# One low part per late row made on GpSimd, no whole blocks behind the first row, another row order and opening

## The edit

Behind the first row no block is whole any more. The fourth late block of each row (`POOL_LOW`) is split too, but its low halves are made by GpSimd, with a semaphore of their own; GpSimd's transfers for the landings are put in its order by slot between them, and the last row's result is stored from the queue of SyncE. The late rows come in another order (`ROWS`), and landings are at least 16 slots apart, not 14, with their stages placed anew. In the opening x comes in five pieces (2, 2, 4, 4 and 4 blocks of columns) instead of four of 4, the later ones just ahead of the loads of blocks 4, 6 and 8.

```diff
--- before.py
+++ after.py
@@ -84,7 +84,9 @@
 OWN = [[n % NB for n, (g, _, _) in JOBS.items() if g is None and n // NB == i] for i in range(NB)]
 LOADED = [n for n, (g, _, _) in JOBS.items() if g is not None]
-LATE = [(r, b) for r in range(NB) for b in range(NB) if (r, b) not in EARLY]
+ROWS = (0, 1, 2, 3, 4, 7, 6, 5, 13, 9, 15, 11, 12, 10, 14, 8)
+LATE = [(i, b) for i, r in enumerate(ROWS) for b in range(NB) if (r, b) not in EARLY]
 def accumulator(g):
@@ -115,16 +117,20 @@
 NS = 3
 HALVES = (slice(0, T // 2), slice(T // 2, T))
-WHOLE = (4,)
+WHOLE = ()
+POOL_LOW = (3,)
 SPLIT = [m for m, (r, b) in enumerate(LATE) if r > 0 and late_row(r).index(b) not in WHOLE]
+BY_POOL = [m for m in SPLIT if late_row(LATE[m][0]).index(LATE[m][1]) in POOL_LOW]
 ROW_ENDS = [max(m for m, (q, _) in enumerate(LATE) if q == r) for r in range(NB)]
-LAND_VECTOR = (4, 9, 10, 12, 14, 16, 16, 17, 20, 21)
-LAND_SCALAR = (9, 12, 13, 19)
-LAND_APART = 14
+LAND_VECTOR = (4, 9, 10, 12, 14, 15, 16, 17, 21, 21)
+LAND_SCALAR = (9, 13, 15, 20)
+LAND_POOL = (5, 19, 22)
+LAND_APART = 16
 LAND_FROM = [2 * ROW_ENDS[0]]
 for r in range(1, NB):
     LAND_FROM.append(max(2 * ROW_ENDS[r], LAND_FROM[-1] + LAND_APART))
@@ -132,6 +138,10 @@
 LAND_TENSOR = 2
 assert all(LAND_FROM[r] + LAND_TENSOR <= 2 * ROW_ENDS[r + 1] for r in range(NB - 1))
 SLOTS = LAND_FROM[-1] + max(LAND_VECTOR)
+X_PIECES = (0, 2, 4, 8, 12, 16)
+X_AHEAD = {4: 2, 6: 3, 8: 4}
 PRE_LINKS = 8
 LIFT_LINKS = 26
...
@@ -289,6 +301,12 @@
             return (half_done, j + 1) if half == 0 else late_count(SPLIT[j])
+        def low_count(m, half):
+            if m in BY_POOL:
+                return pool_lo_ready, 2 * BY_POOL.index(m) + half + 1
+            return lo_ready, 2 * [n for n in SPLIT if n not in BY_POOL].index(m) + half + 1
         def late_loaded(m):
             return ((NB * NB + m) // NA + 1) * 16
@@ -305,19 +323,21 @@
                 k = (i * NB + b) % NA
                 sp.dma_start(pair[k][:, :, :], adj[i, b]).then_inc(adj_loaded[k], 16)
+            def columns(i):
+                cols = slice(X_PIECES[i] * BLK, X_PIECES[i + 1] * BLK)
+                sp.dma_start(x_col[:, cols], x_cols[:, cols]).then_inc(xcol_loaded[i], 16)
             load(0, 0)
             for dst, src in ((w0_sb, w0), (b0_sb, b0), (b1_sb, b1)):
                 sp.dma_start(dst, src).then_inc(small_loaded, 16)
+            columns(0)
             load(0, 1)
-            for i in range(4):
-                cols = slice(i * N // 4, (i + 1) * N // 4)
-                sp.dma_start(x_col[:, cols], x_cols[:, cols]).then_inc(xcol_loaded[i], 16)
-                if i == 0:
-                    for dst, src in ((w1_sb, w1), (w1c_sb[:, 0:P], w1_cols), (eye_sb[:, :], eye),
-                                     (center_sb[:, :], center)):
-                        sp.dma_start(dst, src).then_inc(eye_loaded, 16)
-                if i < 2:
-                    load(0, i + 2)
+            load(0, 2)
+            for dst, src in ((w1_sb, w1), (w1c_sb[:, 0:P], w1_cols), (eye_sb[:, :], eye), (center_sb[:, :], center)):
+                sp.dma_start(dst, src).then_inc(eye_loaded, 16)
+            columns(1)
+            load(0, 3)
             def freed(n):
@@ -328,6 +348,8 @@
             for j, n in enumerate(LOADED):
                 before.setdefault(min(n + 2, NB * NB - 1), []).append((j, *JOBS[n][1:]))
             for n in range(4, NB * NB):
+                if n in X_AHEAD:
+                    columns(X_AHEAD[n])
                 for j, r, b in before.get(n, []):
                     if j >= NO:
                         sp.wait_ge(other_done, j - NO + 1)
@@ -341,7 +363,10 @@
                 else:
                     sem_, value = late_count(m - NA)
                     sp.wait_ge(sem_, value)
-                sp.dma_start(pair[(NB * NB + m) % NA][:, :, :], adj[r, b]).then_inc(adj_loaded[(NB * NB + m) % NA], 16)
+                sp.dma_start(pair[(NB * NB + m) % NA][:, :, :], adj[ROWS[r], b]).then_inc(adj_loaded[(NB * NB + m) % NA], 16)
+            sp.wait_ge(y_ready, NB)
+            sp.dma_start(out_blocks[ROWS[NB - 1]], row[:, :, :]).then_inc(last_stored, 16)
+            sp.wait_ge(last_stored, 16)
         @block.gpsimd
@@ -374,24 +399,41 @@
                     f += 1
                 if n % NB == 5:
                     store_x1(n // NB - 1)
-            pool.dma_start(x_in[:, :, :], x1_dram[0]).then_inc(y_xin_loaded, 16)
+            pool.dma_start(x_in[:, :, :], x1_dram[ROWS[0]]).then_inc(y_xin_loaded, 16)
             pool.wait_ge(part_stored, len(FLUSHES) * 16)
             def load_sums(i):
-                pool.dma_start(part[:, i % 2, :], part_dram[i]).then_inc(part_loaded[i % 2], 16)
+                pool.dma_start(part[:, i % 2, :], part_dram[ROWS[i]]).then_inc(part_loaded[i % 2], 16)
             load_sums(0)
             load_sums(1)
-            for i in range(NB):
-                if i + 2 < NB:
+            def low(m, u):
+                j = SPLIT.index(m)
+                pool.wait_ge(hi_ready, 2 * j + u + 1)
+                pool.tensor_tensor(pair_lo[j % NS][:, HALVES[u], :], pair[(NB * NB + m) % NA][:, HALVES[u], :],
+                                   pair_hi[j % NS][:, HALVES[u], :].bitcast(f32),
+                                   ALU.subtract).then_inc(pool_lo_ready, 1)
+            def move(i, stage):
+                if stage == 0 and i + 2 < NB:
                     pool.wait_ge(y_o_ready, i + 1)
                     load_sums(i + 2)
-                if i + 1 < NB:
+                if stage == 1 and i + 1 < NB:
                     pool.wait_ge(y_sum_ready, i + 1)
-                    pool.dma_start(x_in[:, :, :], x1_dram[i + 1]).then_inc(y_xin_loaded, 16)
-                pool.wait_ge(y_ready, i + 1)
-                pool.dma_start(out_blocks[i], row[:, :, :]).then_inc(out_stored, 16)
-            pool.wait_ge(out_stored, NB * 16)
+                    pool.dma_start(x_in[:, :, :], x1_dram[ROWS[i + 1]]).then_inc(y_xin_loaded, 16)
+                if stage == 2 and i + 1 < NB:
+                    pool.wait_ge(y_ready, i + 1)
+                    pool.dma_start(out_blocks[ROWS[i]], row[:, :, :]).then_inc(out_stored, 16)
+            for slot in range(SLOTS + 3):
+                if slot // 2 in BY_POOL:
+                    low(slot // 2, slot % 2)
+                for i, stage in due(slot, LAND_POOL):
+                    move(i, stage)
+            pool.wait_ge(out_stored, (NB - 1) * 16)
         @block.scalar
@@ -854,7 +896,7 @@
             state["base"], state["count"] = PRE_LINKS + NB * LIFT_LINKS, 0
             for slot in range(SLOTS + 1):
-                if slot // 2 in SPLIT:
+                if slot // 2 in SPLIT and slot // 2 not in BY_POOL:
                     split(slot // 2, slot % 2)
                 for r, stage in due(slot, LAND_VECTOR):
                     land(r, stage)
@@ -879,8 +921,8 @@
             def messages(b):
-                if b % 4 == 0:
-                    pe.wait_ge(xcol_loaded[b // 4], 16)
+                if b in X_PIECES:
+                    pe.wait_ge(xcol_loaded[X_PIECES.index(b)], 16)
                 if b >= 2:
                     pe.wait_ge(msg_ready, b - 1)
                 for t in range(T):
@@ -972,7 +1014,7 @@
                     pe.wait_ge(tan_lo_ready, b + 1)
                     for t in range(T):
                         if t % (T // 2) == 0:
-                            pe.wait_ge(lo_ready, 2 * j + t // (T // 2) + 1)
+                            pe.wait_ge(*low_count(m, t // (T // 2)))
                         hi, lo = tan_hi[:, b, t, :], tan_lo[:, b, t, :]
                         pair_h, pair_l = pair_hi[j % NS][:, t, :], pair_lo[j % NS][:, t, :]
```

More of the change, by code:

```diff
@@ L203, in gnn_kernel @@
         eye_loaded = sem("eye_loaded")
-        xcol_loaded = [sem(f"xcol_loaded{i}") for i in range(4)]
+        xcol_loaded = [sem(f"xcol_loaded{i}") for i in range(len(X_PIECES) - 1)]
         adj_loaded = [sem(f"adj_loaded{i}") for i in range(NA)]
@@ L211, in gnn_kernel @@
         out_stored = sem("out_stored")
+        last_stored = sem("last_stored")
         bias_sq = sem("bias_sq")
@@ L232, in gnn_kernel @@
         lo_ready = sem("lo_ready")
+        pool_lo_ready = sem("pool_lo_ready")
         half_done = sem("half_done")
```

## The program it belongs to

```python
# layer 0
msg = x @ W0 + B0
sens = exp(-(1.0 / adj - 1.0) ** 2 / (2.0 * 0.25))
weights = where(adj < 1.0, sens, 0.0)
x = layernorm(x + weights @ msg)
# layer 1 (hyperbolic)
h = proj(mobius_matvec(weight, x, 1.0), 1.0)
h = proj(mobius_add(h, proj(expmap0(bias, 1.0), 1.0), 1.0), 1.0)
x_tangent = logmap0(h, 1.0)
support_t = adj @ x_tangent
h = proj(expmap0(support_t, 1.0), 1.0)
xt = relu(logmap0(h, 1.0))
x = layernorm(x + proj(expmap0(xt, 1.0), 1.0))
```

## The kernel as it stood

| | |
|---|---|
| median of 3 runs | 1851.17 us (1849.61 to 1851.56) |
| profiled execution, its own time | 1851.06 us |
| its span | 1849.2 us |
| TensorE (PE) busy | 1752.8 us, 95% |
| VectorE (DVE) busy | 1716.4 us, 93% |
| ScalarE (ACT) busy | 1686.0 us, 91% |
| GpSimd (POOL) busy | 70.4 us, 4% |
| mean HBM traffic | 277 GB/s |

### One profiled run, no edit

How to read it: one execution, slowest core, us unless ns; L and a number is a source line. 1 busy time by engine, 2 the same in 40 slices (tenths; PEclk the granted TensorE clock), 3 DMA queues, 4 the chain that set the end, 5 groups by cost and what they waited for, 6 DMA issues and landing times.

```text
span 1849.2 us, 14879 instructions
## 1 busy us (share of the span) xinstructions
PE 1752.8 (95%) x4925; PEld 902.7 (49%) x4925; DVE 1716.4 (93%) x2225; ACT 1686.0 (91%) x1409; POOL 70.4 (4%) x120
## 2 busy tenths in 40 slices
PE   5877999999999999999999999999999999999996
PEld 3433434343444444444444444444444577767774
DVE  6999999999999999999999999999999699999998
ACT  8999999999999999999999999999998477677774
POOL 0000000000000000000000000000000000000000
PEclk8998999999999999999999999999999999999998
DMA  7555777787778886768676766656665899999993
GB/s 310 205 181 219 287 272 294 268 298 255 287 248 309 284 293 243 268 247 288 224 273 203 273 256 244 233 219 230 224 233 205 322 388 404 399 364 393 406 399 149
DMA packets 77741, 513.15 MB, mean 277 GB/s; under 512 B 9312, under 2 KB 10208, under 8 KB 18912
## 3 DMA queue, kind: packets, MB, share of 16 engines
q1 hardware_dynamic: 67104, 481.78, 69.3%
q0 software_dynamic: 10560, 30.42, 5.7%
HBM read 494.34 MB, written 17.83 MB: 277 GB/s over the span
## 4 chain that ended last, share of the span: by engine, by line
ACT 45%; PE 30%; DVE 15%; issue 8%; DMA 2%; SPq 0%; POOL 0%; DVEq 0%; ACTq 0%
ACT wt L412 16%; ACT wt L424 14%; ACT wt L418 14%; PE acc L897 10%; PE acc L924 5%; DVE pair_lo L777 5%; DVE wt L605 3%; PE acc L981 3%; PE acc L979 3%; PE acc L980 3%; PE acc L989 3%; DVE wt L611 2%; DMA pair<-in_adj 2%; PE acc L937 1%; DVE row L850 1%
## 5 line engine op out<-in xcount | busy, mean ns | idle before, releaser
L897 PE MATMUL acc<-wt,msg 128*128 128x512 f32 x2048 | 924.4, 600 | 65.0 <-DVE wt L611 64.9
L897 PEld LDWEIGHTS acc<-wt,msg 128*128 128x128 f32 x2048 | 387.3, 192 | 571.0 <-issue 481.4
L605 DVE SCALAR_TENSOR_TENSOR wt<-pair,wt 128x2048 f32<-128x2048 f32 x256 | 585.5, 2287 | 84.4 <-ACT wt L418 84.0
L611 DVE SCALAR_TENSOR_TENSOR wt<-pair,wt 128x2048 f32<-128x2048 f32 x256 | 584.5, 2284 | 0.0
L412 ACT ACTIVATE wt<-pair 128x2048 f32<-128x2048 f32 x256 | 485.0, 1895 | 11.0 <-DMA pair<-in_adj 9.8
L424 ACT ACTIVATE wt<-wt 128x2048 f32<-128x2048 f32 x256 | 485.1, 1895 | 1.7 <-DVE wt L605 1.7
L418 ACT ACTIVATE wt<-wt 128x2048 f32<-128x2048 f32 x256 | 484.9, 1894 | 0.0
L492 ACT ACTIVATE pair_hi<-pair 128x1024 fp32r<-128x1024 f32 x220 | 224.2, 1052 | 49.4 <-PE acc L981 47.9
L777 DVE TENSOR_TENSOR pair_lo<-pair,pair_hi 128x1024 fp32r<-128x1024 f32 x220 | 258.9, 1216 | 3.1 <-ACT pair_hi L492 1.7
L937 PE MATMUL acc<-other,tan 128*128 128x512 f32 x528 | 237.4, 592 | 0.0
L924 PE MATMUL acc<-pair,tan 128*128 128x512 f32 x456 | 205.0, 592 | 0.0
(11 more groups left out here) (143 smaller groups left out, 649.3 us busy)
## 6 DMA issues: line engine op xcount, KB each, us to landing
pair<-in_adj SPq DMA_DIRECT2D x389, 1024.0 KB, 5.1
other<-in_adj SPq DMA_DIRECT2D x66, 1024.0 KB, 6.9
early_sums<-part POOLq DMA_DIRECT2D x36, 256.0 KB, 4.2
tan<-in_x_cols SPq DMA_DIRECT2D x4, 1024.0 KB, 13.5
x_in<-in_x_cols POOLq DMA_DIRECT2D x16, 256.0 KB, 3.6
x_rows<-row POOLq DMA_DIRECT2D x16, 256.0 KB, 5.6
x_in<-x_rows POOLq DMA_DIRECT2D x16, 256.0 KB, 6.4
part<-early_sums POOLq DMA_DIRECT2D x16, 256.0 KB, 7.2
```

Source lines behind the costliest of these rows:

```text
L605: v.scalar_tensor_tensor(buf, pair[n % NA][:, :, :], 0.5, buf, ALU.subtract, ALU.mult).then_inc(z_ready, 1)
L611: v.scalar_tensor_tensor(buf, pair[n % NA][:, :, :], 1.0, buf, ALU.is_lt, ALU.mult).then_inc(w_ready, 1)
L897: last = mm(acc0[odd][:, :], msg[:, b, t, :], wt[(i * NB + b) % NX][:, t, :], start=(b == 0 and t == 0), stop=(b == NB - 1 and t == T - 1))
```

## Expected

VectorE was taken to bound the late rows and ScalarE the first layer; 1851 - 3 (opening) - 2 (one block less) + 44 (GpSimd holding VectorE up) = 1890 us, with 1843 to 1905 us in 8 of 10 cases.

## Timing with the edit

Slower: a run takes 2.1% more time than it did.

The changed kernel takes 1889.91 us (median of 4 runs, 1889.52 to 1890.83) against 1850.39 us before (4 runs, 1849.53 to 1851.56): the ratio is 1.0212, with a 95% interval from 1.0198 to 1.0227. It is slower by 2.1%.

The account below looks back on a forecast made before the run.

Parts of the forecast that it names:

- VectorE sets the pace of the late rows: Late stretch, 1530 to 1800 us: VectorE busy 96 to 98% and setting the pace, ScalarE about 72%.
- the TensorE time saved by splitting the last whole blocks: Late rows: 14 whole blocks become split, some 7 to 12 us less for TensorE, which is not what ends last.
- ScalarE's 28 more high halves: Late rows: 28 more high halves of 1052 ns put 29 us into ScalarE's free time.
- The hold-up: Late rows: each of 30 GpSimd low halves holds VectorE up, 37 to 73 us together, 44 in the sum.
- 10 of it hidden: Late rows: about 10 us of the 30 GpSimd halves fall beside VectorE's reductions and gaps.
- The other terms: Gains subtracted in the sum: 3 us for the opening, 2 us for VectorE's one block less.
- the opening: First layer, bounded by ScalarE, which waits 8.3 us for blocks: smaller pieces of x give back 2 to 4 us.
- One block less to make low: Late rows: VectorE makes 109 blocks low instead of 110, 2.4 us less.
- The strongest way to the other side: Late rows: GpSimd reads beside VectorE without holding it up; with the other gains 1845 us; faster was given 0.3.

## Review

### Why the prediction was right

**The main cause.** GpSimd's 30 low halves hold VectorE up, and VectorE sets the pace: that costs 49.6 us. With those halves taken away, the fourth block of each row being multiplied whole by TensorE, the kernel took 1840.03 us instead of 1889.91, and VectorE did the same 2223 instructions in 1713.0 instead of 1767.4 us. With no block whole and the 30 halves made by VectorE itself it took 1867.72 us. With 60 subtractions of 128x512 on GpSimd added to the kernel with the fourth block whole, whose results nobody used, it took 1887.41 us; with 120 fills of the same buffer, which read nothing, 1841.87 us. So VectorE is held up by GpSimd's subtractions, which read SBUF. Late low parts and the new order are not the cause. That the reading is what does it rests on the contrast with the fills, which are also shorter. The Trainium skill, "SBUF — State Buffer", section "Who interferes with whom", says that a VectorE instruction with two SBUF inputs contends with a GpSimd instruction that reads SBUF, and not with one that only writes it. With that rule these runs agree: the low halves rose from 1215 to 1274 ns in the mean beside the subtractions and stayed at 1215 ns beside the fills.

**VectorE sets the pace of the late rows.** This held. It was busy 96 to 98% there before, and 98.6% from 1700 to 1800 us after, while TensorE came down to 86% and did 357 matmuls instead of 422. That is why nearly every microsecond for which VectorE is held up comes out at the end (49.6 of some 55). It is also why the TensorE time saved by splitting the last whole blocks brought nothing: with no block whole and all low halves on VectorE the kernel took 27.7 us more than with 15 blocks whole. ScalarE's 28 more high halves, 30.8 us of busy time, fell into its free time, as forecast: VectorE's low halves waited 0.3 us in all.

**The hold-up was put at 37 to 73 us, 10 of it hidden, 44 in the sum.** The mechanism held, and the net term, which measured 49.6 us, was 5.6 us too small. GpSimd's shortest half took 2.334 us, 1.9 of VectorE's 1.22. Thirty of them are 70 us, near the upper end of the range, where the sum goes by about its middle. VectorE's excess is 37 us in six steps of the landings, which work on 4 or 8 elements and took up to 2.4 us instead of 0.17, and 18 us in its own low halves, 55 us in all; so by this estimate about 15 us of GpSimd's 70 fell beside steps that it doesn't disturb, such as the reductions of 0.68 us. Of the 55 us some 5 fill gaps in which VectorE had waited: 20 us are hidden, twice the 10 of the forecast. The price was put too low and so was what is hidden, and the two misses partly cancel. 49.6 us reach the end: from the first low half to the last, 407.6 us in the changed kernel and 358.0 us with the fourth block whole.

**The other terms were put at 3 and 2 us.** They measured 11.3 us together. The first low half starts at 1460.5 us instead of 1465.4: 4.9 us from the opening, as ScalarE's waits for blocks fell from 8.3 to 4.6 us in the first 60 us, and from 9.8 to 5.0 us over the whole first stage. One block less to make low goes with 2.6 us less in the stretch between first and last low half (360.6 us before, 358.0 us with the fourth block whole); forecast were 2.4 us. And the tail, which the prediction left out, is shorter by 3.8 us: from the start of the last low half to the end it took 23.2 us, now 19.4 us. There 2.3 us lie ahead of the last row's addition of its sums, where less of the landing before it is left over, and 1.5 us behind the last row step, where the result is now stored from SyncE's queue. Which of the new row order and the new landing slots earned the 2.3 us was not tried apart.

**The sum.** 49.6 - 4.9 - 2.6 - 3.8 = 38.3 us, which is the difference of the spans, 1887.5 - 1849.2. That the predicted 1890 us is so near is luck: the hold-up was forecast 5.6 us too small, and the gains 6.3 us too small, and the two misses cancel.

**The strongest way to the other side**, GpSimd reading beside VectorE undisturbed at about 1845 us, did not come about. That time fits the kernel without GpSimd's halves, 1840 us. VectorE would have had the same 218 halves to make as there; so, while VectorE sets the pace, the handing over could at best have matched the whole block. No run tried this.

### What to carry to other kernels

An idle GpSimd is no free helper for a full VectorE: where GpSimd's instructions read SBUF as these subtractions do, count them as VectorE time, up to GpSimd's own length. Here a low half lengthened the stretch between first and last low half by 49.6 / 30 = 1.65 us when GpSimd made it and by 26.8 / 30 = 0.89 us when VectorE did (384.8 against 358.0 us); the work would better have stayed on VectorE (1867.7 us) or been left whole on TensorE (1840.0 us). When an added helper lengthens another engine's tiny steps, look at what ran beside them before looking at who waits for whom.

### What was not expected of the hardware

The hold-up falls mostly on the smallest steps. Consecutive low halves of VectorE ran at their own pace, two in 2.35 us, while a GpSimd half whose record had begun made, by the reading above, no headway. Of the steps on 4 or 8 elements per partition 17 then took 2.26 to 2.38 us, and the others their usual time. The longest such step is as long as one GpSimd instruction: 2.38 us beside low halves (shortest 2.33), 1.28 us beside the subtractions of 128x512 (shortest 1.27), 0.58 us beside the fills (shortest 0.53). A step waits, so it seems, for one whole GpSimd instruction, however small it is itself.

Among the lengthened steps are plain TENSOR_SCALAR steps with one tensor input; the one on 8 elements rose from 164 ns in the mean, with the fourth block whole, to 1112 ns. Even the fills, which left the low halves alone, raised it to 262 ns, and the others of its kind to 175 to 240 ns, while TENSOR_TENSOR steps on 4 elements stayed at 157 to 163 ns. The Trainium skill, "SBUF — State Buffer", section "Who interferes with whom", says that a tensor_scalar can enter a mode that takes both ports of VectorE, and contends in it. This fits, but no run here varied the mode.

The time of a GpSimd instruction in the profile can have its own waiting in it: one subtraction of 128x512 took 1271 ns at the least and 3715 ns at the most, for the same work.
